# First layer's scores of both key blocks as one task, norm rows widened on TensorE, the last norm's centring beside its root

## The chip, the cores and the metric

The kernel runs on all 8 NeuronCores of one Trainium2 chip. The batch of 16 sequences is split, two sequences to a core, and no core talks to another. A core has five engines, each with its own queue of instructions that runs strictly in order: TensorE (PE in the profile; its weight loads are PEld), VectorE (DVE), ScalarE (ACT), GpSimd (POOL) and SyncE (SP), which here only starts DMAs. Engines wait for each other through semaphores. The metric is device time in microseconds (us) of the slowest core; lower is better.

## The reference

A core gets x with 2 sequences of 256 tokens and 128 features. There are two layers. Each adds an attention and a block with a mixture of experts to the residual.

```
xn = layernorm(x)
x = x + L0_attn(xn) + L0_ffn(xn)
xn = layernorm(x)
x = x + L1_attn(xn) + L1_ffn(xn)
```

- `L0_attn`: 16 heads of 8 features. The score of query l and key r is `q_l . (k_r + dist_emb[clip(r - l, -64, 8) + 64]) / sqrt(8)`, then softmax, values, output weights.
- `L0_ffn`: `n = norm(xn)*g1 + be1`, `x1 = xn + n + n @ mix_w + mix_b`, a second norm, a router over 8 experts, the two best weighted by their probability, each expert `silu(n @ w1 + b1) @ w2 + b2`, plus the residual x1.
- `L1_attn`: a plain attention with 16 heads.
- `L1_ffn`: an attention of its own, `out1 = norm(xn + attention)*ln1_g + ln1_b`, a router, two of 8 experts (gelu), and at the end `norm(out1 + sum of experts)*ln2_g + ln2_b`.

## The kernel before

There are no loops at run time that matter: the program is one long list of small tasks for each engine. The table `ORDER` (lines 84 to 167) holds for each of SP, PE, ACT, DVE and POOL the names of its tasks in the order in which that engine runs them, such as `scores.3` or `up.12`; the part after the dot is the task's number. Each task waits for the semaphores of what it reads and of the buffers it overwrites. What stands behind a waiting task on its engine waits too.

Tasks that the change and the prediction speak of, in the order of the program:

- Loads are started by SP (lines 441 on) and by ACT (lines 511 on) before the tasks. `rows` holds biases and norm gains that every partition needs; its first five rows (`FIRST_ROWS`) are loaded with one DMA that copies them to all 128 partitions. `spread_once` is a 0/1 matrix, made on the host.
- `var_x`, `norm_x`, `root` (DVE, DVE, POOL): mean and variance, then 1/sqrt on POOL (line 715), then the normed rows. `turn_x` (PE) transposes them, `take_x` (ACT) copies the transpose out of PSUM. `var_n1`, `norm_n1`, `turn_n1` do the same for the block's first norm; `gain_n1` is on POOL.
- `q`, `k`, `v` (PE): projections of the first layer, two halves each; `high_q` and `high_k` (ACT) take the rounded parts, `q_low` and `k_low` (DVE) the rests.
- `spread` (PE) repeats the queries for the relative part and `mask_spread` (DVE) masks them into `qx`; `mask` (POOL, line 741) makes `qm`, the queries of one head at a time. `place` (POOL, lines 771 and 775) clears `vz`, which only the second layer reads. `copy_wk`, `far`, `spread_copy` (POOL) lay out the key weights, the far distances' keys and the spread matrix.
- `scores` (PE, lines 876 to 917): 32 tasks, one for each of 16 units (sequence, heads, half tile of queries) and each of two key blocks of 128. Each does two products of rounded numbers (float32r, line 903), up to two more of those for far keys (line 910), and up to four near blocks of 16 queries in full precision (line 916, two PE instructions to a product). Two PSUM buffers `score[0]` and `score[1]` are used in turn.
- Behind them, for each unit: `partial_max` for each key block, `minus_max` (DVE), `turn_max` (PE), `shift` (POOL, line 751), `subtract` (PE), `exp` (ACT), then `values` and `divide`.
- `up` and `down` (PE): the experts' products, `hidden` and `tanh` (ACT), `silu` and `add` (DVE).
- At the passage between two attentions of the second layer: `turn_x.3`, then `qk.4` (PE, line 1003) projects the queries and keys of attention 4, `high.4` (ACT) and `low.4` (DVE) split them, SP's `put.4` writes them to DRAM and `copies.4` reads them back in another layout; `most.16` (PE, line 1017) is the first product that needs them.
- `fill.N` (PE): N products whose result nobody reads.
- `var_acc`, `root`, `norm_acc`, `store`: the last norm of a sequence and its store.

## Time and profile before

| what | value |
|---|---|
| three runs | 283.22, 283.96, 280.69 us; median 283.22 us |
| the profiled execution | 282.46 us |
| its slowest core, core 5, first to last instruction | 280.7 us |
| PE busy | 257.7 us (92% of the span) |
| DVE, ACT, POOL busy | 189.9, 157.8, 62.2 us (68%, 56%, 22%) |
| mean granted TensorE clock of the cores | 0.981 to 0.990 |

All times of the trace below are of core 5, in us from the start of its span; 1.8 us of the execution lie outside the span. A busy PE counts fills too. A row of the time line has the start, the time from the first start to the last end, the engine, the line, what is written from what, the shapes and the count; in brackets the engine's idle time before it and what ended it. The granted clock (PEclk) is 1.00 at 2.4 GHz and 0.50 at 1.2 GHz.

### The profile page before, as it was taken

How to read it: one execution, taken by the hardware profiler on the slowest of the kernel's cores; microseconds unless marked ns; L12 is line 12 of the kernel's file. 1: busy time of each engine (PE TensorE's matmuls, PEld its weight loads, DVE VectorE, ACT ScalarE, POOL GpSimd, SP SyncE). 2: the span in 40 equal slices, each digit the busy share in tenths (PEclk: the TensorE clock that was granted, in tenths of full speed). 3: DMA queues.
4: the chain of work that ended last, by engine and by line, in shares of the span. 5: the costliest groups of instructions: out<-in, count | busy, mean ns of one | idle time of the engine just before them, and what ended most of it. 6: DMA issues, size and time to landing. Idle time of an engine off the chain costs nothing.

```text
span 280.7 us, 6295 instructions; the slowest of 8 cores (276.3 to 280.7 us)
## 1 busy us (share of the span) xinstructions
PE 257.7 (92%) x2387; PEld 216.9 (77%) x2387; DVE 189.9 (68%) x474; ACT 157.8 (56%) x309; POOL 62.2 (22%) x70
## 2 busy tenths in 40 slices
PE   6478799999999989999999999989999999999991
PEld 4367678898978879868887876777788777989990
DVE  3388998997877668798999963458887114264224
ACT  2140258472742654768427687992335999992530
POOL 6276551341552332051000020400000003000000
PEclk9889799999999999999999999999999999999998
DMA  4889898000000000045100000131300000000000
GB/s 97 251 225 278 150 289 262 2 2 0 1 2 2 0 2 0 2 154 164 60 2 19 2 21 0 77 116 75 112 4 19 21 2 2 2 0 19 4 0 19
DMA packets 13516, 17.27 MB, mean 62 GB/s; under 512 B 2016, under 2 KB 8560, under 8 KB 13488
## 3 DMA queue, kind: packets, MB, share of 16 engines
q1 hardware_dynamic: 12688, 16.50, 20.5%
q10 hardware_dynamic: 800, 0.39, 0.5%
q8 instruction: 19, 0.31, 0.5%
q14 instruction: 9, 0.07, 0.1%
HBM read 14.00 MB, written 2.36 MB: 58 GB/s over the span
## 4 chain that ended last, share of the span: by engine, by line
PE 73%; DVE 10%; DMA 6%; ACT 4%; issue 3%; SPq 1%; POOL 1%; ACTq 1%; DVEq 0%; POOLq 0%
PE up_bank L1065 13%; PE down_bank L1084 10%; PE value_bank L1084 9%; PE score L1065 6%; PE score L916 5%; PE value_bank L983 4%; DMA wv<-in_L_attn_Wv 3%; PE small L848 3%; PE score L1017 3%; PE score L957 3%; PE value_bank L976 3%; PE score L1031 2%; PE score L903 2%; DVE pm L1276 2%; PE small L840 2%
## 5 line engine op out<-in xcount | busy, mean ns | idle before, releaser
L593 ACT ACTIVATE probs<-score 128x1024 f32<-128x1024 f32 x48 | 47.7, 1023 | 17.8 <-PE score L957 13.7
L1065 PE MATMUL up_bank<-hidT,w 128*128 128x256 f32 x176 | 46.9, 389 | 0.8 <-ACT half_up L568 0.4
L1316 DVE TENSOR_REDUCE most<-score 128x4 f32<-128x1024 f32 x32 | 38.1, 1221 | 5.3 <-PE score L1017 3.8
L715 POOL TENSOR_TENSOR rstd<-ve,half 128x2 f32<-128x2 f32 x12 | 8.6, 720 | 148.6 <-DVE ve L1216 148.5
L568 ACT ACTIVATE half_up<-up_bank,half_b 128x256 f32<-128x256 f32 x64 | 26.9, 474 | 24.4 <-PE up_bank L1065 22.1
L1065 PEld LDWEIGHTS up_bank<-hidT,w 128*128 128x128 f32 x176 | 30.2, 190 | 6.3 <-ACT half_up L568 1.8
L1084 PE MATMUL down_bank<-w,hT 128*128 128x128 f32 x256 | 32.9, 277 | 0.0
L1084 PE MATMUL value_bank<-w,hT 128*128 128x128 f32 x256 | 32.8, 277 | 0.0
L1084 PEld LDWEIGHTS down_bank<-w,hT 128*128 128x128 f32 x256 | 31.1, 192 | 1.5 <-issue 0.2
L1084 PEld LDWEIGHTS value_bank<-w,hT 128*128 128x128 f32 x256 | 30.9, 192 | 1.1
L1395 DVE SCALAR_TENSOR_TENSOR hT<-tanh_up,half_up 128x512 f32<-128x512 f32 x32 | 22.4, 705 | 3.7 <-ACT tanh_up L576 2.9
L1276 DVE TRANSPOSE_TENSOR_REDUCE pm<-score 128x16 f32<-128x512 f32 x32 | 22.1, 704 | 3.8 <-PE score L916 1.9
L751 POOL TENSOR_TENSOR shift<-nm,const 16x512 fp32r<-16x512 f32 x16 | 17.2, 1078 | 32.6 <-DVE nm L1289 32.3
L916 PE MATMUL score<-qx,toep 128*128 128x128 f32 x168 | 22.7, 275 | 0.0
L576 ACT ACTIVATE tanh_up<-half_up 128x512 f32<-128x512 f32 x32 | 20.2, 632 | 1.0
L916 PEld LDWEIGHTS score<-qx,toep 128*128 128x128 f32 x168 | 20.8, 191 | 0.0
L570 ACT ACTIVATE hT<-up_bank,b 128x256 f32<-128x256 f32 x24 | 10.0, 470 | 17.1 <-PE up_bank L1065 17.1
L1065 PE MATMUL score<-hidT,w 128*128 128x256 f32 x80 | 19.0, 381 | 0.0
L741 POOL TENSOR_TENSOR qm<-qs,const 128x1024 fp32r<-128x1024 f32 x8 | 16.0, 2003 | 9.6 <-PE score L916 9.2
L570 ACT ACTIVATE hT<-score,b 128x256 f32<-128x256 f32 x40 | 15.9, 485 | 3.9 <-PE score L1065 3.9
L983 PE MATMUL value_bank<-probs,vz 128*32 128x128 f32 x512 | 17.3, 276 | 0.2 <-DVEq L1419 0.2
L1065 PEld LDWEIGHTS score<-hidT,w 128*128 128x128 f32 x80 | 14.5, 191 | 1.8 <-issue 0.2
(174 smaller groups left out, 415.0 us busy)
## 6 DMA issues: line engine op xcount, KB each, us to landing
w<-in_L_ffn_w SPq DMA_DIRECT2D x2, 1024.0 KB, 11.5
w<-in_L_ffn_We SPq DMA_DIRECT2D x2, 1024.0 KB, 12.0
by_head<-halves SPq DMA_DIRECT2D x4, 512.0 KB, 2.9
ks<-by_head SPq DMA_DIRECT2D x12, 128.0 KB, 2.7
qs<-by_head SPq DMA_DIRECT2D x12, 128.0 KB, 2.7
qs<-mostT SPq DMA_DIRECT2D x4, 128.0 KB, 2.6
rows<-in_rows SPq DMA_DIRECT2D x1, 448.0 KB, 6.4
rows<-in_rows SPq DMA_DIRECT2D x1, 320.0 KB, 9.5
```

The source lines that it names most:

```text
L568: last = act.activation(half_up[:, i % 2, ft % 2, :], src, ACT.Identity, scale=0.5, bias=half_b1[:, at])
L570: last = act.activation(hT[:, e % HIDDEN, ft, :], src, ACT.Gelu, bias=b1[:, 1, at])
L576: act.activation(tanh_up[:, i % 2, :, :], half_up[:, i % 2, :, :], ACT.Tanh).then_inc(tanh_done.sem, 1)
L593: act.activation(probs[:, x % KEPT, :], src[:, :], ACT.Exp, scale=SCALE).then_inc(probs_ready.sem, 1)
L751: pool.tensor_tensor(shift[0:16, k % 2, :, :], nm[:, k % 2, :].unsqueeze(1).broadcast_to((16, 16, 32)), const[0:16, EYE16:EYE16 + 16].unsq ...
L916: last = pe.matmul(view[:, :, m * RHO:(m + 1) * RHO], toep[:, at:at + P], qx[:, s // T % 2, :, l0:l0 + RHO], start=False, stop=True, skip_ ...
L983: last = pe.matmul(values_out[GD * n:GD * (n + 1), 0:P], vz[:, att % 2, kb, u, PAIR * (z % G) + e, :], p[:, at:at + P], start=u == kb == 0 ...
L1065: last = pe.matmul(hidden_bank(i)[:, (ft % 2) * L:(ft % 2 + 1) * L], w1[:, layer_of(f), e, ft * P:(ft + 1) * P], hidT[:, f % B, :], start= ...
L1084: last = pe.matmul(down_out[place][:, t * D:(t + 1) * D], hT[:, e % HIDDEN, ft, t * P:(t + 1) * P], w2[:, layer_of(f), e, ft, :], start=ft ...
L1276: last = v.tensor_reduce(pm[:, k % 2, kb * 16:(kb + 1) * 16], score_of(("scores", k))[:, kb * UH * U:(kb + 1) * UH * U].rearrange("p (b c) ...
L1316: v.tensor_reduce(most[:, att % 2, :, PAIR * jp:PAIR * jp + PAIR, g].rearrange("p t e -> p e t"), score_of(("most", m)).rearrange("p (e t ...
L1395: v.scalar_tensor_tensor(hT[:, e % HIDDEN, 2 * pair:2 * pair + 2, :], tanh_up[:, i % 2, :, :], 1.0, half_up[:, i % 2, :, :], ALU.add, ALU. ...
```

## The change

1. `scores.k` is now one task for both key blocks of unit k, 16 tasks instead of 32. It does the rounded products and the far keys of both blocks first, then the near blocks of both. The signal for a block comes when its last product is done.
2. The first five rows are loaded once, as one row of 640 numbers on one partition. `widen_rows.0` on PE (behind nine fills, ahead of `turn_x.0`) multiplies a column of ones with them, and `take_rows.0` on ACT (ahead of `take_x.0`) copies the result from PSUM into `rows`. The load of `cols` moves from ACT's queue to SP's, ahead of this row.
3. The host's `spread` matrix and its load are gone; `spread_copy` on POOL makes it from the identity, in two copies of 32 partitions.
4. At the end `centre_acc` multiplies (sum - mean) with the gain while POOL works out the root, and `norm_acc` is one pass of (that times root) + residual.
5. `ORDER` is another table throughout. The number of fills goes from 31 to 28.

```diff
-            def scores(i):
-                k, kb = divmod(i, T)
+            def scores(k):
...
-                for group in range(PAIR):
-                    last = pe.matmul(view[:, group * GH:(group + 1) * GH, :],
...
-                for m in blocks:
...
-                last.then_inc(scores_ready.sem, 1)
+                last, places = [None] * T, []
+                for kb in range(T):
...
+                    for group in range(PAIR):
+                        last[kb] = pe.matmul(view[:, group * GH:(group + 1) * GH, :],
+                                             ks[:, att % 2, PAIR * heads + group, kb * P:(kb + 1) * P],
+                                             qm[:, s % 2, group, :, u * U:(u + 1) * U], start=group == 0, stop=False,
+                                             skip_group_check=True)
+                    for lo, hi in ((0, near[0]), (near[1], U)):
...
+                    places.append((kb, view, range(near[0] // RHO, near[1] // RHO)))
+                if not len(places[0][2]):
+                    last[0].then_inc(scores_ready.sem, 1)
+                for kb, view, blocks in places:
+                    for m in blocks:
...
+                        last[kb] = pe.matmul(view[:, :, m * RHO:(m + 1) * RHO], toep[:, at:at + P],
...
+                    if kb == 0 and len(blocks) and len(places[1][2]):
+                        last[0].then_inc(scores_ready.sem, 1)
+                if len(places[1][2]):
+                    last[1].then_inc(scores_ready.sem, 1)
+                elif len(places[0][2]):
+                    last[0].then_inc(scores_ready.sem, 2)
+                else:
+                    last[1].then_inc(scores_ready.sem, 1)
...
+            load(sp, cols_loaded, cols[:, :], a["cols"])
+            load(sp, rows_loaded, rows_once[:, :], a["rows"][0:FIRST_ROWS].rearrange("(o r) d -> o (r d)", o=1))
             load(sp, mix_loaded, mixw[:, :], a["L0_ffn_mix_w"])
-            load(sp, rows_loaded, rows[:, 0:FIRST_ROWS, :], a["rows"][0:FIRST_ROWS].partition_broadcast(P))
...
-            load(act, cols_loaded, cols[:, :], a["cols"])
-            load(act, spread_loaded, spread_once[:, :], a["spread"])
...
+                elif what == "take_rows":
+                    act.wait_ge(rows_widened, 1)
+                    act.activation(rows[:, 0:4, :], score[0][:, 512:1024].rearrange("p (r d) -> p r d", r=4), ACT.Copy)
+                    act.activation(rows[:, 4, :], down_bank[:, 0:D], ACT.Copy).then_inc(rows_ready, 1)
...
+                elif what == "widen_rows":
+                    pe.wait_ge(rows_loaded, counts[rows_loaded])
+                    one = ones[0:1, :].bitcast(f32)
+                    pe.matmul(score[0][:, 512:1024], one, rows_once[:, 0:4 * D], start=True, stop=True)
+                    pe.matmul(down_bank[:, 0:D], one, rows_once[:, 4 * D:], start=True, stop=True).then_inc(rows_widened, 1)
...
+                elif what == "centre_acc":
+                    g = rows[:, ROWS.index("L1_ffn_ln2_g"), :]
+                    for t in range(T):
+                        last = v.scalar_tensor_tensor(n1[:, b, t, :], acc[:, b, t, :], mv[:, t, 0:1], g, ALU.subtract, ALU.mult)
+                    link(last)
                 elif what == "norm_acc":
-                    link(norm(tiles(acc[:, b]), n1[:, b]))
-                    link(v.tensor_tensor(n1[:, b], n1[:, b], row("L1_ffn_ln2_g"), ALU.mult))
-                    v.tensor_tensor(batch(i), res[:, b], n1[:, b], ALU.add).then_inc(out_ready.sem, 1)
+                    done[rstd_ready] += 1
+                    v.wait_ge(rstd_ready, done[rstd_ready])
+                    for t in range(T):
+                        last = v.scalar_tensor_tensor(batch(i)[:, t, :], n1[:, b, t, :], rstd[:, t:t + 1], res[:, b, t, :],
+                                                      ALU.mult, ALU.add)
+                    last.then_inc(out_ready.sem, 1)
```

The table's effect is shown at three places. The first is POOL right behind the clearing of its buffers at the start. The row `rstd` is `root`. Before:

```order
L705 MEMSET gT 128x256
L715 ISA
L715 TENSOR_TENSOR rstd<-ve,half 128x2
L729 COPY wk<-wk_once 128x512
L715 TENSOR_TENSOR rstd<-ve,half 128x2
L781 CAST far_keys<-far 128x256
L784 TENSOR_TENSOR far_keys<-far,far_keys 32x256
L802 CAST spread<-spread_once 64x512
```

The same place of the changed kernel, up to the second `root`:

```order
L707 MEMSET gT 128x256
L773 MEMSET vz 128x2048
L777 MEMSET vz 128x4x8 x2
L806 CAST spread<-eye 32x512 x2
L731 COPY wk<-wk_once 128x512
L717 ISA
L717 TENSOR_TENSOR rstd<-ve,half 128x2
L783 CAST far_keys<-far 128x256
L786 TENSOR_TENSOR far_keys<-far,far_keys 32x256
L717 TENSOR_TENSOR rstd<-ve,half 128x2
```

The clearing of `vz`, the two spread copies and the copy of the key weights now stand ahead of the first root, and the far keys ahead of the second.

The second place is PE at its first projections (`wq`, `wk`, `wv` name q, k and v). Before:

```order
L840 MATMUL small<-eye,xn 128x128 x2
L945 MATMUL score<-shift,ones 128x512 x2
L856 MATMUL score<-xT,wq 128x256 x2
L848 MATMUL small<-wv,xT 128x128 x2
L856 MATMUL score<-xT,wk 128x256 x2
L840 MATMUL small<-eye,n 128x128 x2
L856 MATMUL up_bank<-xT,wk 128x256 x2
```

The same place of the changed kernel:

```order
L1179 MATMUL score<-rows_once,ones 128x512
L1180 MATMUL down_bank<-rows_once,ones 128x128
L845 MATMUL small<-eye,xn 128x128 x2
L958 MATMUL score<-shift,ones 128x512 x2
L861 MATMUL score<-xT,wq 128x256 x2
L861 MATMUL score<-xT,wk 128x256 x2
L861 MATMUL up_bank<-xT,wk 128x256 x2
L845 MATMUL small<-eye,n 128x128 x2
```

The widening stands ahead of the first transpose, and v is gone from between q and k (it now comes behind the first `subtract`).

The third place is PE between `turn_x.3` and `qk.4`. Before, the last twelve of its rows, up to `qk.4` (`wqk`); five more, from `turn_x.3` on, lie ahead of them:

```order
L848 MATMUL small<-wv,xT 128x128 x2
L995 MATMUL down_bank<-eye,pv 128x128
L1102 MATMUL down_bank<-eye 128x128 x2
L995 MATMUL down_bank<-eye,pv 128x128
L983 MATMUL value_bank<-probs,vz 32x128 x16
L840 MATMUL small<-eye,ao 128x128 x2
L1031 MATMUL score<-qs,ks 128x256 x8
L995 MATMUL down_bank<-eye,pv 128x128
L848 MATMUL small<-wo,aoT 128x128 x2
L1102 MATMUL down_bank<-eye 128x128
L1031 MATMUL score<-qs,ks 128x256 x4
L1003 MATMUL small<-xT,wqk 128x256 x2
```

The changed kernel from `turn_x.3` to behind `qk.4`:

```order
L845 MATMUL small<-eye,xn 128x128 x2
L1008 MATMUL down_bank<-eye,pv 128x128
L1044 MATMUL score<-qs,ks 128x256 x8
L1016 MATMUL small<-xT,wqk 128x256 x2
L1008 MATMUL down_bank<-eye,pv 128x128
L996 MATMUL value_bank<-probs,vz 32x128 x16
L1044 MATMUL score<-qs,ks 128x256 x8
```

Two rows, one of `turn_values` and one of two `score` tasks, now lie between the transpose and `qk.4`, instead of fifteen.

## Rows read from the trace of the kernel before

**Rows 1.** Windows of core 5: stretch, length, PE PEld DVE ACT POOL busy, PEclk, DMA, GB/s

```profile
0.00:35.00 35.00, 24.98 (x119) 19.42 (x120) 22.92 (x57) 8.27 (x15) 20.04 (x31) 0.90 0.79 200
35.00:274.00 239.00, 231.94 (x2267) 196.96 (x2265) 163.77 (x407) 149.20 (x293) 41.52 (x38) 1.00 0.14 42
...
170.00:190.00 20.00, 17.50 (x234) 13.67 (x224) 8.93 (x42) 17.00 (x32) 3.09 (x4) 1.00 0.20 68
```

**Rows 2.** Time line of PE at the start: q.0, v.0, k.0, first scores

```profile
7.67 1.10 PE L856 MATMUL score<-xT,wq 128*128 128x256 f32 x4
...
12.21 1.05 PE L848 MATMUL small<-wv,xT 128*128 128x128 f32 x4 [3.43 <-DMA wv<-in_L_attn_Wv]
13.05 1.91 PE L856 MATMUL score<-xT,wk 128*128 128x256 f32 x4
...
22.46 0.40 PE L903 MATMUL score<-qm,ks 128*128 128x256 f32 x2
```

**Rows 3.** Time line of POOL at the start

```profile
4.85 0.69 POOL L715 TENSOR_TENSOR rstd<-ve,half 128x2 f32<-128x2 f32 x1 [0.90 <-DVE ve L1216]
...
13.75 0.61 POOL L802 CAST spread<-spread_once 64x512 fp32r<-64x512 f32 x1
...
17.16 1.80 POOL L771 MEMSET vz<- 128x2048 f32 x1
19.02 0.36 POOL L775 MEMSET vz<- 128x32 f32 x2
```

**Rows 4.** Time line of DVE ahead of the first mask_spread

```profile
15.94 0.88 DVE L1265 SCALAR_TENSOR_TENSOR ks<-score,cols,ks 32x256 fp32r<-32x256 f32 x2 [0.98 <-ACT ks L535]
...
17.70 1.28 DVE L1216 TENSOR_SCALAR ve<-mv 128x2 f32<-128x2 f32 x1
19.02 0.69 DVE L1250 TENSOR_TENSOR qx<-small,const 128x512 f32<-128x512 f32 x1
```

**Rows 5.** Issues of DMAs: queue, count, KB each, median us from issue to landing

```profile
toep<-in_toep SPq DMA_DIRECT2D x1, 248.0 KB, 9.3
...
wq_once<-in_L_attn_Wq SPq DMA_DIRECT2D x1, 64.0 KB, 2.8
...
cols<-in_cols ACTq DMA_DIRECT2D x1, 8.0 KB, 6.7
```

**Rows 6.** Time line of ACT: two copies out of PSUM, 512 columns in all

```profile
15.00 0.84 ACT L535 ACTIVATE ks<-score,cols 128x256 fp32r<-128x256 f32 x2 [5.28 <-PE score L856]
```

**Rows 7.** Time line of PE: rounded pairs, first and last behind full precision

```profile
23.51 0.49 PE L903 MATMUL score<-qm,ks 128*128 128x256 f32 x2
...
35.24 0.48 PE L903 MATMUL score<-qm,ks 128*128 128x256 f32 x2
35.56 0.40 PE L910 MATMUL score<-qm,far_keys 128*128 128x256 f32 x2
35.79 0.40 PE L903 MATMUL score<-qm,ks 128*128 128x256 f32 x2
...
118.18 0.58 PE L903 MATMUL score<-qm,ks 128*128 128x256 f32 x2
```

**Rows 8.** Time line of PE from turn_x.3 to most.16

```profile
168.31 0.44 PE L840 MATMUL small<-eye,xn 128*128 128x128 f32 x2
...
176.04 1.13 PE L1003 MATMUL small<-xT,wqk 128*128 128x256 f32 x4
...
187.17 1.33 PE L1102 MATMUL down_bank<-eye 128*128 128x128 f32 x10
190.02 0.51 PE L1017 MATMUL score<-ks,qs 32*128 32x256 f32 x8 [1.52 <-DMA qs<-by_head]
```

**Rows 9.** Time line of SP's queue: put.4

```profile
178.92 0.33 SPq L476 DMA_DIRECT2D by_head<-halves  x1
```

**Rows 10.** Time line of DVE at the end: the last norm_acc

```profile
276.53 0.60 DVE L1223 TENSOR_SCALAR n<-acc,mv,rstd 128x128 f32<-128x128 f32 x2 [0.55 <-POOL rstd L715]
...
277.62 0.42 DVE L1504 TENSOR_TENSOR X<-res,n 128x256 f32<-128x256 f32 x1
```

More of the change, by code:

```diff
@@ L86 @@
     "tensor": """
-        fill.10 turn_x.0 fill.2 q.0 v.0 k.0 turn_n1.0 k.1 q.1 spread.0 spread.1 fill.3 spread.2 fill.1 spread.3 fill.1
-        mix.0 fill.2 scores.0 scores.1 spread.4 scores.2 scores.3 turn_max.0 spread.5 turn_max.1 spread.6 subtract.0
-        subtract.1 spread.7 scores.4 scores.5 turn_x.1 scores.6 scores.7 turn_hid.0 values.0 k.2 turn_max.2 up.0
-        turn_values.0 up.1 subtract.2 logits.0 up.2 turn_max.3 scores.8 v.1 up.3 subtract.3 scores.9 up.4 turn_n1.1
-        values.1 turn_max.4 up.5 mix.1 scores.10 down.0 q.2 subtract.4 scores.11 down.1 down.2 up.6 turn_max.5 scores.12
@@ L117 @@
-        down.60 down.61 down.62 down.63 turn_ao.5 o.5
+        fill.9 widen_rows.0 turn_x.0 fill.2 q.0 k.0 k.1 turn_n1.0 q.1 spread.0 spread.1 fill.3 spread.2 fill.1 spread.3
+        fill.1 mix.0 fill.1 scores.0 scores.1 spread.4 turn_max.0 spread.5 fill.3 subtract.0 v.0 turn_max.1 spread.6
+        scores.2 turn_hid.0 subtract.1 up.0 spread.7 scores.3 logits.0 up.1 turn_max.2 values.0 up.2 turn_max.3
+        subtract.2 turn_x.1 turn_values.0 up.3 subtract.3 q.2 up.4 values.1 scores.4 scores.5 turn_gates.0 down.0 down.1
@@ new lines @@
+        subtract.10 turn_max.11 up.15 b2.0 scores.12 subtract.11 down.14 down.15 turn_max.12 scores.13 turn_hid.1
+        values.5 subtract.12 up.16 turn_max.13 logits.1 scores.14 turn_x.2 turn_values.5 subtract.13 qk.2 up.17
+        scores.15 up.18 qk.3 turn_max.14 values.6 up.19 turn_max.15 v.2 up.20 turn_values.6 v.3 subtract.14 subtract.15
+        up.21 turn_gates.1 most.0 most.1 values.7 up.22 b2.1 most.2 most.3 down.16 down.17 down.18 down.19 most.4 most.5
+        up.23 down.20 down.21 up.24 most.6 most.7 down.22 up.25 turn_values.7 down.23 up.26 turn_ao.1 most.8 most.9
@@ L166 @@
-        add_o.5 norm_acc.3
+        var_x.0 norm_x.0 var_n1.0 norm_n1.0 bias0.0 q_low.0 k_low.0 k_low.1 mask_spread.0 mask_spread.1 mask_spread.2
+        mask_spread.3 add_mix.0 q_low.1 var_x1.0 partial_max.0 partial_max.1 mask_spread.4 minus_max.0 partial_max.2
+        mask_spread.5 partial_max.3 take_v.0 norm_x1.0 mask_spread.6 minus_max.1 var_x.1 partial_max.4 partial_max.5
+        norm_x.1 mask_spread.7 silu.0 partial_max.6 take_logits.0 minus_max.2 partial_max.7 silu.1 minus_max.3 router.0
@@ L167 @@
+        choose.3 centre_acc.2 norm_acc.2 add.24 add_b2.3 add.25 add.26 add.27 add.28 add.29 add.30 add.31 var_acc.3
+        add_o.5 centre_acc.3 norm_acc.3
     """,
     "gpsimd": """
[L169 to L171 removed]
@@ L172 @@
-        root.7 clear.4 root.8 clear.5 gain_hid.2 root.9 gain_hid.3 root.10 root.11
+        place.0 spread_copy.0 copy_wk.0 root.0 far.0 root.1 mask.0 gain_n1.0 half_b1.0 mask.1 root.2 mask.2 shift.0
+        shift.1 root.3 mask.3 shift.2 shift.3 root.4 mask.4 shift.4 shift.5 clear.2 mask.5 shift.6 gain_n1.1 shift.7
+        shift.8 mask.6 shift.9 mask.7 shift.10 shift.11 root.5 shift.12 root.6 shift.13 clear.3 shift.14 shift.15 root.7
+        clear.4 root.8 clear.5 gain_hid.2 root.9 gain_hid.3 root.10 root.11
@@ L185, in score_users @@
     for what, i in work("tensor"):
-        if what == "scores" and i % T == 0:
-            found.append((what, i // T))
+        if what == "scores":
+            found.append((what, i))
         elif what in ("most", "score"):
@@ L1093, in _ @@
                 if what == "fill":
-                    if ("scores", 3) not in begun:
+                    if ("scores", 1) not in begun:
                         fill(i, score[1][:, 512:1024])
@@ L1534, in constants @@
     return c
-def spreads():
-    import numpy as np
-    row, col = np.arange(2 * GD)[:, None] % GD, np.arange(P)[None, :] % HD
-    return np.concatenate([row == h * HD + col for h in range(GH)], axis=1).astype(np.float32)
 def kernel(**inputs):
```

194 lines of the change are left out of this document (89 added, 105 removed).

## The prediction, made before the changed kernel was run

> **What bounds the kernel now.** I read the busy times by stretch first. From 35 to 274 us PE is busy for 231.94 of 239 us at full clock, so all its standing in these 239 us is 7.1 us [rows 1]. There the kernel is bound by PE: less work on PE, or a wait of PE closed, shortens it; work taken from another engine doesn't. In the first 35 us PE is busy for 24.98 us, stands for 10.0 us, and its mean clock is 0.90 [rows 1]. The end, behind PE's last products, is a chain of short steps on DVE and POOL. So I read three places more closely: the start, engine by engine; the passage around 170 to 190 us; and the end. The whole table of orders is new, but the sum of PE's work is not, so I price what I can follow and keep the rest for the range.
>
> **The start: 2.0 us gained.** Two effects pull against each other.
>
> Lost: on POOL the first root starts at 4.85, and POOL has been free since 4.85 - 0.90 = 3.95 [rows 3]. Now the clearing of vz (1.80 + 0.36), two spread copies and the copy of wk stand ahead of it. A spread copy of half the partitions and the same columns I price like the old one, 0.61, and wk, with twice the partitions of that and as many columns, alike [rows 3]. That is 2.16 + 3 x 0.61 = 4.0, so the root starts at about 8.0 instead of 4.85, some 3.2 later. The ISA row ahead of the root ran before inside POOL's idle 0.90, so it costs 0 to 0.9 more; I take it near 0 since nothing of it is seen. xn, turn_x, take_x and q.0 all follow: q.0 starts at 7.67 + 3.2 = 10.9 [rows 2].
>
> Gained: v.0 stood between q.0 and k.0, and PE waited 3.43 us there for the load of wv; k.0 came at 13.05 [rows 2]. Now k.0 follows q.0. Before, PE had stood ahead of v.0, and the same four products took 1.91 in k.0 against 1.10 in q.0 [rows 2]: half clock after the stand. In the changed kernel PE stands ahead of turn_x, so I give the half clock to q.0: 10.9 + 1.9 = 12.8 for k.0's start, and about 1.1 for k.0 itself, as the clock comes back. k.0 ends near 13.9 instead of 14.96, a lead of 1.0.
> Then DVE: between k_low.0's end (15.94 + 0.88 = 16.82) and the first mask_spread (19.02) lay var_x.1, 2.2 us, of which one tiny instruction took 1.28 while POOL cleared vz (17.16 to 18.96) [rows 3, 4]. Now var_x.1 comes later and k_low.1 (0.88) stands there: 1.3 more. That makes 2.3; I take 2.0 for the wait of k_low.1 on its own products. The first scores, at 22.46 before [rows 2], then start near 20.5. Behind them PE has nearly always work, so I let the lead stay.
>
> Bounds: 4.0 gained, if no product at half clock (0.9) and the shorter chains behind the first scores (root, masks and maxima are ordered anew) give some 1.1 more; 0.4 lost, if the loads are late (rival 1).
>
> The widened rows cost PE 640 columns (1.10 for q.0's 512 columns, so 1.4) and ACT two copies (0.84 for 512 columns, so 1.05) [rows 2, 6]. With the row landed by 7.5 they end before turn_x's result at about 10, so they cost nothing; the cover is the root's delay. Without it they stand ahead of take_x with their full 2.4. The single row is 2.5 KB in place of 320 KB, and spread's load is gone too; toep, behind both, took 9.3 us [rows 5]. Both should land earlier, so I take the second root, now behind far.0 and so behind toep, as not delayed.
>
> One row speaks against this: cols, 8 KB, took 6.7 us to land, more than twice the 2.8 of the 64 KB of wq_once [rows 5], and cols now stands ahead of the row on SP's queue. The Trainium skill, "DMA: Bandwidth & Descriptors", section "Specifications", asks for at least 512 B in a piece for full rate and says that below it the engine reads, modifies and writes; cols has 64 B to a partition. The trace agrees in the direction (6.7 against 2.8), though cols also flew among the 320 KB. By that rule the row lands late, and the start is that of rival 1.
>
> **Scores: 1.0 us gained.** The number of products is the same. But a pair of rounded products takes 35.56 - 35.24 = 0.32 behind a transpose in full precision, and 35.79 - 35.56 = 0.23 behind another rounded pair [rows 7]. Each turn from full precision to rounded costs some 0.09 us of PE. Of the 32 old tasks 19 begin behind full precision, the first at 23.51, the last at 118.18 [rows 7], since the second block mostly follows the first one's near blocks; in the new order 8 of 16 do (1, 4, 5, 9, 12 to 15). 11 x 0.09 = 1.0, in a stretch that PE bounds. Bounds: 0, if the extra is hidden by weight loads elsewhere, and 1.5.
>
> **The passage: 2.0 us gained.** From turn_x.3 (168.31) to most.16 (190.02) are 21.7 us; most.16 waited 1.52 us for the copies after a fill of ten products of 1.33 [rows 8]. From 170 to 190 PE is busy for 17.50 of 20, so it stands for 2.5 [rows 1], and the 24 fill products, at 0.133 each, are 3.2: 5.7 us are of no use. The chain that ends last is qk.4 (176.04) to put.4 (178.92) to the copies' landing [rows 8, 9]. In the new order qk.4 comes behind two rows instead of fifteen, some 5.5 us earlier against turn_x.3, but high.4 stands behind exp.25 on ACT, about 1 us. So put.4 and the landing come 4.5 earlier, 17.2 after turn_x.3. v.4, v.5, up.33 and turn_values.15 (about 2.5 us of PE) now follow most.16, so PE has 21.7 - 5.7 - 2.5 = 13.5 of work to fill 17.2: 3.7 without use instead of 5.7. Gain 2.0; bounds 0 (ACT's exps set the pace) and 4.
>
> **The end: 0.75 us gained.** DVE stood 0.55 for the root until 276.53, then did three passes, the first of 0.60, and ended at 277.62 + 0.42 = 278.04 [rows 10]. Now the centring, priced like the pass of 0.60, starts when DVE is free at 275.98 and ends near 276.65, 0.12 behind the root, and one pass of 0.60 ends at 277.29. Bounds 0.5 and 0.9.
>
> **The sum.** 2.0 + 1.0 + 2.0 + 0.75 = 5.75. Against the profiled execution's own 282.46 that gives 276.7; the three runs' median of 283.22 stands 0.76 higher, and from it the sum gives 277.5. I take 277.0. The other edits cost nothing that I can see: two issues fewer on ACT are ahead of a table load that is hidden, and one more on SP delays loads that nothing waits for.
>
> **Rivals.**
>
> 1. The start gives nothing. The row, started at about 2.2, lands after cols' 6.7 at 8.9, and with 1.4 and 1.05 take_x comes at 11.4 instead of 10.3: start 0.9 gained. Or toep still takes 9.3 from a start at 3.6: 12.9, with far.0's two steps 13.9, and the second root holds bias0 and q_low.0 behind it on DVE by about 2.4: start 0.4 lost. For it: cols' row; against it: 445 KB fewer in flight. Time 283.2 - 3.75 - 0.3 = 279.2. The rule on small pieces, cited above, leads here.
> 2. The change doesn't do what it says: the turn to rounded products was hidden, ACT sets the passage, and rival 1 holds. Only the end is left, and half a microsecond: 282.
> 3. Slower: the block's signal comes late. The other block's rounded and far pairs (0.23 to 0.32 each) now lie ahead of the first block's near products, and the first maximum can start up to 0.55 later. If maximum, turn, shift and subtract of each unit end in a wait of PE, 16 x 0.55 = 8.8 are added: 277.5 + 8.8 = 286.3. It decides from about 11 of 16 units on. For it: the chain is long, over four engines. Against it: PE stands for only 7.1 of 239 us, and DVE is busy for 163.77 of 239 [rows 1], so such chains are hidden behind the experts' products.
> 4. Better: no half clock at the start, its bound of 4.0, and the passage closed to its bound: 277.0 - 3.5 = 273.5.
>
> **How the numbers follow.** Forecast 0.50 (its own range 275 to 279), rival 1 0.20, rival 2 0.11, rival 3 0.09, rival 4 0.10. A measurement of this kernel can tell about 1% from no change: 280.4 to 286.0. Faster: forecast, rivals 1 and 4, 0.80; within 1%: rival 2, 0.11; slower: rival 3, 0.09. The range from 273.5 to 282 takes in all but rival 3 and the tails.
>
> **What would show it.** The first root on POOL near 8.0 and PE's wait for wv gone; first scores near 20.5; the row landed before 7.5 and toep before 9; a rounded pair behind a rounded pair at 0.23 and about 11 fewer at 0.32; from turn_x.3 to most.16 some 17 us, with PE waiting less than 4; the last pass on DVE ended 0.8 behind the last root instead of 1.5. Wrong would be: turn_x held by the widening; PE standing more than 9 us between 35 us and its last products; or a first scores no earlier than 22.

## The result, and the profile after

The changed kernel is slower by 0.85%: 283.78 us median against 281.38 us, each of 20 runs; the ratio is 1.0085, 95% interval 1.0067 to 1.0103, so +2.4 us where 5.75 less were forecast. Executions with one die at a lower clock are left out of every comparison here; the experiments e11, e13 and e16 have no others, e7, e8 and e18 have two each, e2 and e6 three.

The windows of the changed kernel's slowest core, core 7, in the three stretches of [rows 1] (the same columns):

```profile
0.00:35.00 35.00, 25.81 (x106) 19.36 (x107) 21.44 (x50) 8.10 (x16) 18.87 (x30) 0.83 0.81 223
35.00:274.00 239.00, 233.31 (x2273) 198.49 (x2273) 164.25 (x412) 150.78 (x294) 43.42 (x40) 0.99 0.13 37
170.00:190.00 20.00, 17.69 (x241) 12.22 (x239) 11.06 (x38) 17.34 (x30) 3.10 (x4) 0.91 0.34 112
```

In the first 35 us the granted clock is 0.83 in place of 0.90, and PE does 106 instructions in place of 119. From 35 us on it stands a little less than before (239 - 233.31 = 5.7 in place of 7.1), but some of that time runs at half clock.

The start. PE's time line on core 7, to be held against [rows 2]:

```profile
6.12 1.15 PE L1179 MATMUL score<-rows_once,ones 1*128 1x512 f32 x2
...
10.48 0.66 PE L845 MATMUL small<-eye,xn 128*128 128x128 f32 x2 [2.98 <-DVE xn L1243]
...
11.79 1.96 PE L861 MATMUL score<-xT,wq 128*128 128x256 f32 x4
13.54 1.91 PE L861 MATMUL score<-xT,wk 128*128 128x256 f32 x4
15.24 1.63 PE L861 MATMUL up_bank<-xT,wk 128*128 128x256 f32 x4
...
22.24 0.71 PE L905 MATMUL score<-qm,ks 128*128 128x256 f32 x4
```

and POOL's on the same core, to be held against [rows 3]:

```profile
4.10 1.81 POOL L773 MEMSET vz<- 128x2048 f32 x1
5.97 0.36 POOL L777 MEMSET vz<- 128x32 f32 x2
6.39 1.27 POOL L806 CAST spread<-eye 32x512 fp32r<-32x512 f32 x2
7.72 0.61 POOL L731 COPY wk<-wk_once 128x512 f32<-128x512 f32 x1
8.41 0.69 POOL L717 TENSOR_TENSOR rstd<-ve,half 128x2 f32<-128x2 f32 x1
```

The wait for wv is gone, and the widening is over before the transpose can start. But POOL works without a gap up to the root at 8.41, PE stands 2.98 us for xn, and then not only q.0 but k.0 and k.1 run at half clock: 1.96, 1.91 and 1.63 for what takes 1.10 at full (the granted clock is 0.50 from 11.5 to 15.2 us). The first scores come at 22.24, no earlier than the 22.46 of [rows 2].

That comparison flatters the change, because core 5 of the profiled execution of before, the slowest, was not like the others. The same place on core 3 of that execution:

```profile
7.63 1.10 PE L856 MATMUL score<-xT,wq 128*128 128x256 f32 x4
9.60 0.71 PE L848 MATMUL small<-wv,xT 128*128 128x128 f32 x4 [0.87 <-DMA wv<-in_L_attn_Wv]
10.15 1.03 PE L856 MATMUL score<-xT,wk 128*128 128x256 f32 x4
...
19.69 0.63 PE L903 MATMUL score<-qm,ks 128*128 128x256 f32 x2
```

PE waited 0.87 us for wv here; over the cores other than core 5 this wait is between 0 and 1.64, on core 5 alone 3.43. So I took milestones of PE from the traces of all eight cores of a kernel; medians in us:

| | before | changed | roots first (e1) | late root (e17) | e10 | e15 |
|---|---|---|---|---|---|---|
| first scores | 19.7 | 21.3 | 19.5 | 21.8 | 20.4 | 19.5 |
| turn_x.2 | 112.8 | 114.6 | 114.1 | 115.1 | 113.3 | 112.2 |
| turn_x.3 to most.16 | 21.4 | 16.9 | 16.5 | 21.2 | 15.9 | 15.7 |
| turn_x.3 to score.16 | 47.0 | 46.0 | 45.7 | 46.8 | 44.8 | 44.6 |

e1, e17, e10 and e15 are experiments of the next section. Each column is one execution, and two executions differ: e10 has the start of the kernel before unchanged, and its first scores lie 0.7 later.

Seven cores of before began their scores between 18.9 and 20.1, all eight of the changed kernel between 20.75 and 22.24. At turn_x.2 the changed kernel is 1.8 behind, 112.8 to 114.6. That this is the same delay the table does not show: in e1 the first scores are back at 19.5, and turn_x.2 still stands at 114.1. The profiled execution of the changed kernel took 282.38 us, 1.4 under its median, that of e1 282.62, 1.5 over its median of 281.1, so what the start is worth in time has to be read from the runs, not from these two columns.

The loads themselves landed sooner, as forecast. Issues of core 7, in the form of [rows 5]:

```profile
toep<-in_toep SPq DMA_DIRECT2D x1, 248.0 KB, 4.1
...
cols<-in_cols SPq DMA_DIRECT2D x1, 8.0 KB, 3.7
```

against 9.3 and 6.7 on core 5 of before. Over all cores toep took 5.9 to 9.3 before and 3.5 to 4.1 in the changed kernel, cols 3.9 to 6.7 and 3.7 to 4.4. Core 5 was the odd one here too.

The passage, PE's time line on core 7, to be held against [rows 8]:

```profile
169.79 0.44 PE L845 MATMUL small<-eye,xn 128*128 128x128 f32 x2
...
171.17 1.13 PE L1016 MATMUL small<-xT,wqk 128*128 128x256 f32 x4
...
186.69 0.69 PE L1030 MATMUL score<-ks,qs 32*128 32x256 f32 x8
...
190.25 1.35 PE L1115 MATMUL down_bank<-eye 128*128 128x128 f32 x10 [1.25 <-issue]
```

most.16 stands 16.9 behind turn_x.3 in place of 21.7. But nine fills and a stand of 1.25 now come behind most.17, and part of most.16 runs at half clock (0.69 in place of 0.51). What moved there is paid for behind it: from most.16 to score.16 the changed kernel takes 29.0 in the median of the cores, the kernel before 25.6.

The end, first the root on POOL, then DVE, to be held against [rows 10]:

```profile
276.46 0.69 POOL L717 TENSOR_TENSOR rstd<-ve,half 128x2 f32<-128x2 f32 x1 [25.49 <-DVE ve L1236]
```

```profile
276.79 0.62 DVE L1523 SCALAR_TENSOR_TENSOR n<-acc,mv,rows 128x128 f32<-128x128 f32 x2
277.44 0.62 DVE L1529 SCALAR_TENSOR_TENSOR X<-n,rstd,res 128x128 f32<-128x128 f32 x2
```

The last pass ends at 278.06, 0.91 behind the root's end (277.15); before it was 278.04 - 276.53 = 1.51 [rows 10].

One part of the 2.4 us lies in no span. Over all executions the slowest core's span has a median of 280.6 in the changed kernel; in before, with 21 executions beside the first experiments, it is 279.4. That is 1.2. The other 1.0 is the distance between the time and that span, 2.8 in place of 1.8. It is 2.6 in e1, too, and 1.8 in e10, e12, e15 and e17. The traces don't show where it lies, and it stays open.

### The profile page after: what moved, and what is told of

Same layout as the page of the kernel before. It is cut to its first block, busy times and chain, and to the rows that moved or that the text cites. A ratio compares the mean times of both kernels' runs of the same rounds, so it can differ in the third digit from the quotient of the medians.

```text
span 279.8 us, 6295 instructions; the slowest of 8 cores (277.7 to 280.3 us)
## 1 busy us (share of the span) xinstructions
PE 259.4 (93%) x2386; PEld 217.3 (78%) x2386; DVE 189.1 (68%) x474; ACT 159.1 (57%) x311; POOL 62.8 (22%) x71
## 4 chain that ended last, share of the span: by engine, by line
PE 68%; DVE 13%; DMA 6%; POOL 4%; issue 3%; ACT 2%; SPq 2%; DVEq 1%; POOLq 0%; ACTq 0%
PE up_bank L1078 11%; PE down_bank L1097 10%; PE value_bank L1097 10%; PE score L1078 6%; PE score L922 4%; PE small L853 3%; DMA qs<-by_head 3%; PE score L1030 3%; DMA by_head<-halves 3%; PE value_bank L996 3%; PE score L970 2%; PE score L1044 2%; SPq L485 2%; PE score L905 2%; PE value_bank L989 2%
## 5 line engine op out<-in xcount | busy, mean ns | idle before, releaser
L591 ACT ACTIVATE probs<-score 128x1024 f32<-128x1024 f32 x48 | 47.5, 1021 | 20.3 <-PE score L970 16.7
L1078 PE MATMUL up_bank<-hidT,w 128*128 128x256 f32 x176 | 48.3, 397 | 0.3 <-ACT hT L568 0.3
L1415 DVE SCALAR_TENSOR_TENSOR hT<-tanh_up,half_up 128x512 f32<-128x512 f32 x32 | 24.4, 775 | 3.9 <-ACT tanh_up L574 2.9
L753 POOL TENSOR_TENSOR shift<-nm,const 16x512 fp32r<-16x512 f32 x16 | 17.8, 1114 | 29.2 <-DVE nm L1309 28.8
L922 PE MATMUL score<-qx,toep 128*128 128x128 f32 x168 | 21.4, 275 | 0.0
L574 ACT ACTIVATE tanh_up<-half_up 128x512 f32<-128x512 f32 x32 | 20.1, 633 | 1.5 <-ACT gT L520 0.4
L568 ACT ACTIVATE hT<-score,b 128x256 f32<-128x256 f32 x40 | 15.9, 478 | 8.0 <-PE score L1078 7.8
L922 PEld LDWEIGHTS score<-qx,toep 128*128 128x128 f32 x168 | 20.1, 192 | 0.0
L743 POOL TENSOR_TENSOR qm<-qs,const 128x1024 fp32r<-128x1024 f32 x8 | 15.2, 1904 | 17.8 <-PE score L922 13.7
L1078 PE MATMUL score<-hidT,w 128*128 128x256 f32 x80 | 18.9, 381 | 0.0
```

The lines of the kernel that those rows point to most:

```text
L568: last = act.activation(hT[:, e % HIDDEN, ft, :], src, ACT.Gelu, bias=b1[:, 1, at])
L574: act.activation(tanh_up[:, i % 2, :, :], half_up[:, i % 2, :, :], ACT.Tanh).then_inc(tanh_done.sem, 1)
L591: act.activation(probs[:, x % KEPT, :], src[:, :], ACT.Exp, scale=SCALE).then_inc(probs_ready.sem, 1)
L753: pool.tensor_tensor(shift[0:16, k % 2, :, :], nm[:, k % 2, :].unsqueeze(1).broadcast_to((16, 16, 32)), const[0:16, EYE16:EYE16 + 16].unsq ...
L922: last[kb] = pe.matmul(view[:, :, m * RHO:(m + 1) * RHO], toep[:, at:at + P], qx[:, s // T % 2, :, l0:l0 + RHO], start=False, stop=True, s ...
L1078: last = pe.matmul(hidden_bank(i)[:, (ft % 2) * L:(ft % 2 + 1) * L], w1[:, layer_of(f), e, ft * P:(ft + 1) * P], hidT[:, f % B, :], start= ...
```

## The experiments

Each ratio is to the kernel before in the same call. Theory A: POOL's order delays the first root, and the start is lost. Theory B: the merged scores with rounded products first cost (the prediction's rival 3). Theory C: the second unit's maximum waits in a ring behind the first unit's subtract.

### The first root

e1 puts the roots first in the changed kernel:

```diff
-place.0 spread_copy.0 copy_wk.0 root.0 far.0 root.1 mask.0
+root.0 copy_wk.0 root.1 far.0 spread_copy.0 place.0 mask.0
```

> The changed kernel, with POOL's first tasks in the old order (root.0, copy_wk.0, root.1, far.0, spread_copy.0, and only then place.0). Theory A, the late root loses the start: q.0 moves from 11.8 to about 8.5, the half clock behind TensorE's stand ahead of turn_x.0 goes, the first scores come near 19 instead of 20.8 to 22.2, and the time falls by 2: ratio to the kernel before 1.000 to 1.003 instead of 1.0085. Theory B, the merged scores with rounded products first are what costs (rival 3): the first scores come earlier all the same, but the time stays at 1.006 to 1.0085. Theory C, the second unit's maximum waits in a ring (DVE's minus_max.1 behind take_v.0, which waits for v.0 behind subtract.0 on TensorE): the second exp moves by as much as the first, and the time falls by 2 as in A.

Measured: 0.9991 (0.9967 to 1.0014), against 1.0085: 2.7 us come back, a little more than theory A asked, and more than theory B allows. Of these, 2.2 lie in the slowest core's span (median over all executions 280.6 to 278.4). The edit of POOL's order alone is the size of the whole loss.

e17 does the reverse, the late root alone in the kernel before:

```diff
-root.0 copy_wk.0 root.1 far.0 spread_copy.0 gain_n1.0 place.0 mask.0
+place.0 copy_wk.0 root.0 root.1 far.0 spread_copy.0 gain_n1.0 mask.0
```

> The kernel before, with place.0 and copy_wk.0 ahead of root.0 on POOL and nothing else: far.0 stays behind root.1. Theory A: q.0 at 9.5 to 9.9 instead of 7.4 to 8.1 and TensorE at half clock behind its stand ahead of turn_x.0; the time goes up by 1.5 to 2.5, ratio 1.005 to 1.009. If most of the 4.1 us of e14 came from the wait for toep ahead of root.1: 1.000 to 1.004.

Measured: 1.0114 (1.0075 to 1.0153), +3.2 us. PE on core 0, where q.0 takes 2.05 behind the stand:

```profile
8.57 0.41 PE L840 MATMUL small<-eye,xn 128*128 128x128 f32 x2 [2.25 <-DVE xn L1223]
...
9.54 2.05 PE L856 MATMUL score<-xT,wq 128*128 128x256 f32 x4
...
21.80 0.63 PE L903 MATMUL score<-qm,ks 128*128 128x256 f32 x2
```

The root at 7.09 instead of some 4.8 delays q.0 by 2.0 and the first scores by 2.1 in the median. The loss is more than the 1.5 to 2.5 of theory A; the 1.1 beyond the delay of the first scores is not traced. So the cause, POOL's first tasks ahead of the root, is shown from both sides. Both edits move the clearing of vz as well as the root; what ties the loss to the root is that POOL runs without a gap up to it (to 8.41 in the changed kernel, to 7.09 here) and that PE stands for xn behind it.

e14, made ahead of it, also had far.0 ahead of root.1:

```diff
-root.0 copy_wk.0 root.1 far.0 spread_copy.0 gain_n1.0 place.0 mask.0
+place.0 copy_wk.0 root.0 far.0 root.1 spread_copy.0 gain_n1.0 mask.0
```

> The kernel before, with POOL's first tasks alone in an order like the changed kernel's: place.0 and copy_wk.0 ahead of root.0, far.0 ahead of root.1, spread_copy.0 behind. Theory A: root.0 starts near 7.1 (4.85 before), q.0 near 10.3, the first scores some 1.5 to 2.5 later than the 18.9 to 20.1 of seven cores, and the time goes up by 1.5 to 2.5: ratio 1.005 to 1.009. If the start's delay is taken up by waits further on (the wait for wv lies behind q.0): 1.000 to 1.003.

Measured: 1.0146 (1.0109 to 1.0182), +4.1, more than any theory said. POOL waits for toep ahead of far.0, on core 0 for 4.12 us, and root.1 stands behind it at 13.06. The two edits together were not the test I meant, hence e17. In the changed kernel toep lands in time for this order.

### Scores

e3 does the first block whole and then the second, inside the merged task:

```diff
-                for kb, view, blocks in places:
-                    for m in blocks:
+                    blocks = range(near[0] // RHO, near[1] // RHO)
...
+                    for m in blocks:
...
+                    last.then_inc(scores_ready.sem, 1)
```

> The changed kernel with its table, but each score task does the first block whole (rounded, far, near) and then the second, as before. By the prediction's term the 11 turns to rounded products come back with 0.09 each: 1.0 slower than the changed kernel, ratio 1.012. By theory B (rival 3, late signal of the first block) it is faster than the changed kernel by at least 1: 1.004 or less. If the order inside the task is worth nothing: 1.0085.

Measured: 1.0070 (1.0047 to 1.0094). The interval holds neither the 1.012 that would bring the forecast gain back as a loss, nor the 1.004 that would take rival 3's loss away. The order inside the task is worth nothing that can be told from the changed kernel's 1.0085. The time line of PE on core 6 for one unit, first of the changed kernel:

```profile
61.62 0.63 PE L905 MATMUL score<-qm,ks 128*128 128x256 f32 x4
62.10 1.95 PE L922 MATMUL score<-qx,toep 128*128 128x128 f32 x16
63.97 1.08 PE L989 MATMUL value_bank<-probs,vp 128*32 128x128 f32 x32
```

then of e3:

```profile
61.06 0.40 PE L904 MATMUL score<-qm,ks 128*128 128x256 f32 x2
61.30 1.05 PE L916 MATMUL score<-qx,toep 128*128 128x128 f32 x8
62.11 0.48 PE L904 MATMUL score<-qm,ks 128*128 128x256 f32 x2
62.43 1.05 PE L916 MATMUL score<-qx,toep 128*128 128x128 f32 x8
63.41 1.08 PE L976 MATMUL value_bank<-probs,vp 128*32 128x128 f32 x32
```

Both units take 2.35 us from their first product to the next task (63.97 - 61.62, 63.41 - 61.06). The second rounded pair of e3 does take 0.32 to the next row, 0.09 more than 0.23; but the eight full-precision instructions ahead of it take 0.81, where half of the sixteen above take 1.87 / 2 = 0.93. The price of the turn is given back by the neighbour row.

e2 puts all the new parts into the table of before, each merged task at the second block's place; e18 has `scores.4 v.1 up.3 subtract.3 up.4` instead, the first block's place:

```diff
-scores.8 v.1 up.3 subtract.3 scores.9 up.4
+v.1 up.3 subtract.3 scores.4 up.4
```

> All the new parts (merged scores with rounded products first, widened rows, spread from the identity, centring beside the root) in the old table of orders: each merged score task stands where the second block's task stood, widen_rows.0 ahead of turn_x.0, take_rows.0 ahead of take_x.0. Theory A and C, the table is what lost the time: the parts bring 0.6 at the end, up to 1.0 of turns to rounded products, and v.0's wait for its load (0 to 1.6 on seven cores, 3.43 on one) is gone: ratio 0.988 to 0.996. Theory B, the merged scores cost: 1.003 to 1.01, the time of the changed kernel or near it.

> As e2 (all new parts in the old table), but each merged score task stands where the first block's task stood. If the late first block cost the 15 us: 1.000 to 1.015, and TensorE's waits at turn_max for DVE's maxima, 6.2 us in e2, fall below 3. If the merging holds the other engines either way: 1.03 to 1.055.

Measured: e2 1.0548 (1.0490 to 1.0607), far outside what any theory allowed; e18 1.0224 (1.0172 to 1.0276), between its two cases. Both lose in the first layer: turn_x.2 has a median of 124.3 in e2 and 120.8 in e18. PE's waits for the maxima (us in total, times, longest), on the slowest core of before, of e2 and of e18:

```profile
PE down_bank L950 <- DVE pm L1283: 3.1, 3, 1.8
```

```profile
PE down_bank L964 <- DVE pm L1304: 6.2, 5, 2.0
```

```profile
PE down_bank L964 <- DVE pm L1304: 2.7, 4, 1.4
```

So rival 3's mechanism exists: with a block's scores late, turn_max holds PE 3.1 us longer in e2 than in before. But that is a small part of the 15 us, and in e18 these waits are no longer than in before, while 6.3 us are lost all the same. What else the old table loses with the new parts was not held apart. In the changed kernel the waits are 2.1 on this core, so its table makes room for the merged task. No run has the merging and that table apart; I had priced the merging alone.

e4 moves the second unit's maximum ahead on DVE; e7 has roots first and restores the order of that chain on PE, POOL and ScalarE too:

```diff
-partial_max.3 take_v.0 norm_x1.0 mask_spread.6 minus_max.1
+partial_max.3 minus_max.1 take_v.0 norm_x1.0 mask_spread.6
```

```diff
-turn_max.0 spread.5 fill.3 subtract.0 v.0 turn_max.1 spread.6 scores.2 turn_hid.0 subtract.1 up.0
+turn_max.0 spread.5 fill.1 turn_max.1 subtract.0 subtract.1 v.0 spread.6 scores.2 turn_hid.0 up.0
```

> The changed kernel, with DVE's minus_max.1 moved ahead of take_v.0, norm_x1.0 and mask_spread.6. Theory C: the second exp, at 36 to 38.7 in the changed kernel, comes about 3 earlier, up.0 and what follows no longer fill the gap, and the time falls by 1 to 3: ratio 0.998 to 1.005. Theories A and B: exp.1 comes earlier, the time stays within 0.5: 1.007 to 1.0085.

> The changed kernel with the roots first on POOL, and the second unit's chain as in the kernel before: turn_max.1 ahead of subtract.0 on TensorE, var_x1.0 behind minus_max.1 on DVE, its root behind shift.1 on POOL, exp.1 ahead of take_hid.0 on ScalarE. The second exp comes within 2 of the first instead of 5.5 to 7 behind. Theory C (the ring at the second unit costs TensorE's stands and half clock between 20 and 35): 1 to 2 faster than with the roots first alone, ratio 0.992 to 0.996. If the ring is hidden by the experts' products: 0.998 to 1.000.

Measured: e4 1.0088 (1.0053 to 1.0124), with exp.1 still at 35.6 to 38.9, since PE's turn_max.1 stood behind subtract.0 all the same. e7 1.0041 (0.9969 to 1.0113) from two executions; exp.1 came 2.0 to 2.5 behind exp.0, and that brought nothing measurable. Theory C, which asked for 0.992 to 0.996 of e7, falls: the second unit's late exp costs nothing that these runs can tell.

### Passage and end

e10 is the kernel before up to turn_x.3, with the new table on every engine and the new tail behind; e9 is the changed kernel up to there, with the old table behind; e5 is the kernel before with the new tail alone (point 4 of the change: the centring beside the last root). On PE and DVE, of e10 and of the tail:

```diff
-turn_x.3 turn_values.9 score.8 score.9 values.11 v.4 turn_values.10 fill.2 turn_values.11 values.12 turn_ao.2
+turn_x.3 turn_values.9 score.8 score.9 qk.4 turn_values.10 values.11 score.10 score.11 turn_values.11 values.12
...
-                    link(norm(tiles(acc[:, b]), n1[:, b]))
-                    link(v.tensor_tensor(n1[:, b], n1[:, b], row("L1_ffn_ln2_g"), ALU.mult))
...
+                        last = v.scalar_tensor_tensor(batch(i)[:, t, :], n1[:, b, t, :], rstd[:, t:t + 1], res[:, b, t, :],
+                                                      ALU.mult, ALU.add)
```

> The kernel before with its scores, loads and table up to turn_x.3, and behind it the new table and the new tail. By the prediction 2.0 and 0.75 faster: ratio 0.990. By the traces 0.4 and 0.6 faster: 0.996 to 0.997. In every kernel with the new table behind turn_x.3 so far the time lay 2.4 to 3.0 above the slowest span: if that table is what does it, 2.4 or more here, and the ratio is 0.998 to 1.001.

> The changed kernel, with the new table on every engine up to the second sequence's last transpose (turn_x.3 on TensorE, take_values.10 on ScalarE, bias1.3 on DVE, root.7 on POOL), and the table of before behind it; the parts are all new. By the prediction's term the new passage is worth 2.0: 2.0 slower than the changed kernel, ratio 1.015. By the traces, where turn_x.3 to turn_hid.3 took 66.9 before and 66.5 in the changed kernel (medians of the cores): 0 to 0.5 slower, 1.0085 to 1.010.

> The kernel before, with the last norm's centring beside the root alone. The prediction's term of 0.75, by the trace of the changed kernel 0.6: ratio 0.997 to 0.9985, the last pass on DVE ends 0.9 behind the last root. In all kernels with the new parts so far the time lies 2.6 to 3.0 above the slowest core's span instead of 1.8. If the new tail causes that, the ratio is 1.001 and the difference is 2.6 or more; if not, it stays at 1.8.

Measured: e10 0.9944 (0.9912 to 0.9975), 1.6 us faster; e9 1.0106 (1.0038 to 1.0174); e5 0.9993 (0.9940 to 1.0047), which can't tell 0.6 from nothing. e9's interval holds the changed kernel's 1.0085 as well as the 1.015 of the prediction's term, so for the passage there only the traces are left. PE in e10 on core 3:

```profile
165.43 0.44 PE L840 MATMUL small<-eye,xn 128*128 128x128 f32 x2
...
180.67 0.51 PE L1017 MATMUL score<-ks,qs 32*128 32x256 f32 x8
184.03 1.35 PE L1102 MATMUL down_bank<-eye 128*128 128x128 f32 x10 [1.09 <-issue]
```

Here most.16 runs at full clock (0.51), and turn_x.3 to score.16 takes 44.8 in the median. In the changed kernel it takes 46.0, and six of its eight cores fall to half clock between 180 and 190; in before none did, in e10 two. So the passage brought about 2 up to score.16 behind the old first part (47.0 to 44.8). Behind the new one it brought 0.5: e9, with the same first part and the old passage, takes 46.4. Behind score.16 the new order gives 0.5 back (score.16 to turn_hid.3: 20.1 before and in e9, 20.5 in the changed kernel and e10), as b2.2 and down.40 moved there. In the changed kernel that takes back the whole gain: turn_x.3 to turn_hid.3 is 66.5 there and in e9.

e8 has roots first and takes the nine fills behind most.17 away:

```diff
-turn_values.15 fill.5 most.18 most.19 fill.2 up.34 turn_ao.3 fill.2 up.35
+turn_values.15 most.18 most.19 up.34 turn_ao.3 up.35
```

> The changed kernel with the roots first on POOL, and without the nine fills that now stand behind most.17 in the last passage (18 instructions of 0.133, and 1.25 of standing ahead of the first). If they only stand in the way: 2.4 to 3.6 faster than with the roots first alone, ratio 0.987 to 0.991, and from most.16 to score.16 some 26 instead of 29. If they only fill a wait for the copies or for DVE's maxima: TensorE stands there instead, the ratio stays at 0.998 to 1.000, or goes up if the clock halves there.

Measured: 1.0068 (0.9998 to 1.0137) from two executions, so the time is inconclusive. The windows from 185 to 195 us, of core 1 and then of core 4, show both answers in one execution:

```profile
185.00:195.00 10.00, 8.15 (x27) 5.87 (x28) 6.28 (x12) 3.57 (x11) 0.00 (x0) 0.53 0.22 65
```

```profile
185.00:195.00 10.00, 8.48 (x61) 6.72 (x62) 8.42 (x24) 5.12 (x15) 0.00 (x0) 1.00 0.23 66
```

PE was busy for much the same time; core 1, at half clock, did 27 instructions and core 4, at full clock, 61. From most.16 to score.16 they took 32.4 and 27.6 us, with the fills 29. The time counts the slowest core.

### Loads

e6 is the kernel before with the new loads alone; e13 (the same edit as e11) is roots first with the widening behind the transpose:

```diff
-fill.9 widen_rows.0 turn_x.0 fill.2 q.0
+fill.10 turn_x.0 widen_rows.0 q.0
```

> The kernel before with its table, and the new loads alone (five rows loaded once and widened on TensorE, cols on SP's queue, spread from the identity); scores and tail as before. If the loads are worth what the trace of the kernel before says over all cores (v.0 waited for wv 0 to 1.64 on seven cores, 3.43 on one), the slowest cores gain about 1: ratio 0.995 to 0.998, and q.0 stays near 8. If the widening holds turn_x.0 and take_x.0, q.0 comes at 9.5 or later and the ratio is 1.000 or more. If the loads cause the larger distance between time and span: 2.6 or more instead of 1.8.

> The same edit as e11: the changed kernel with the roots first on POOL, widen_rows.0 behind turn_x.0, take_rows.0 behind take_x.0. If the widening ahead of turn_x.0 held q.0: first scores at 17 to 20, and 0.5 to 1.5 faster than the roots first alone: ratio 0.994 to 0.998. If TensorE's slow rate in the first 12 us or DVE behind it sets the first exp: 0.999 as before that edit.

Measured: e6 1.0047 (0.9990 to 1.0103), from three executions: no gain by the loads alone is seen. q.0 came at 8.4 to 10.3, where it is at 7.6 to 8.1 in before. The same in e1, on core 5 and then on core 3:

```profile
5.80 1.12 PE L1179 MATMUL score<-rows_once,ones 1*128 1x512 f32 x2
...
8.37 1.10 PE L861 MATMUL score<-xT,wq 128*128 128x256 f32 x4 [0.40 <-ACT xT L520]
```

```profile
6.12 2.07 PE L1179 MATMUL score<-rows_once,ones 1*128 1x512 f32 x2
...
9.89 2.00 PE L861 MATMUL score<-xT,wq 128*128 128x256 f32 x4
```

Where the root isn't late, the widening and its copies do hold turn_x.0 and take_x.0. e11, e13 and e16 (e10 with v.0 behind q.1) give no time to compare: e13's ratio of 1.0546 says nothing of its edit, and e16's question, whether the loads are worth more than moving v.0, stays open. Cores 3 to 5 of e13 begin their scores at 16.4 to 16.7, but exp.0 comes at 27.9 to 28.2, where cores of before that began at 18.9 to 19.7 had it at 27.6 to 28.6. What holds it is seen in e1 on core 5, which began its scores at 16.84; DVE first and then PE:

```profile
17.85 1.99 DVE L1226 TENSOR_TENSOR x<-x,xn 128x256 f32<-128x256 f32 x1
...
23.17 1.49 DVE L1303 TENSOR_TENSOR pm<-pm 128x16 f32<-128x16 f32 x1
```

```profile
24.80 0.27 PE L963 MATMUL down_bank<-eye,pm 128*16 128x128 f32 x1 [3.50 <-DVE pm L1303]
```

PE waits 3.50 us for the first maximum: DVE has x1 and its variance ahead of it. The sum for x1 in the first row takes 1.99, beside a mask on POOL from 17.67 to 19.56; on core 3 of before, with no mask beside it, it took 0.46.

### The better version

e15 (the same kernel as e12) keeps before's scores and its table up to turn_x.3, takes the new loads with the widening behind turn_x.0, and the new table and tail behind:

```diff
-fill.10 turn_x.0 fill.2 q.0 v.0 k.0
+fill.10 turn_x.0 widen_rows.0 q.0 v.0 k.0
...
-copy_wq.0 take_x.0 high_q.0
+copy_wq.0 take_x.0 take_rows.0 high_q.0
```

> Scores as before (block by block, 32 tasks) and the table of before up to turn_x.3, with the new loads and the widening behind turn_x.0 and take_x.0; behind turn_x.3 the new table, and the new tail. If the loads are worth the wait for wv (0 to 1.64 on seven cores, 3.43 on one) and the passage and tail what the traces show (0.4 and 0.6): 1.5 to 2.0 faster than before, ratio 0.993 to 0.995, faster than either kernel. If time and span lie 2.6 apart with the new table behind turn_x.3, 0.996 to 0.998.

> The same kernel as e12: scores block by block and the table of before up to turn_x.3 with the new loads and the late widening, the new table and tail behind: ratio 0.992 to 0.996, faster than either kernel.

Measured: e12 0.9939 (0.9892 to 0.9985), e15 0.9911 (0.9878 to 0.9944): 2.5 us faster than before and some 5 faster than the changed kernel. Against e10 the gain by the loads is not proven, as the intervals overlap.

## Why the prediction was wrong, step by step

- **The start is the step that failed**, in "The start: 2.0 us gained". Its mechanics held on one side: the root came at 8.41 (forecast 8.0), the row and toep landed early, the wait for wv was gone, and rival 1 fell. The gain of 1.0 at k.0 rested on the wait of 3.43 [rows 2], which was the odd one of eight cores: the others waited 0 to 1.64, so a typical core had little to gain and 3.2 to lose. Read from core 3 instead, the same working says that k.0's end goes from 10.15 + 1.03 = 11.2 to 13.9: a loss. The second miss is of size, "I give the half clock to q.0" alone: on core 7 it lasted over q.0, k.0 and k.1, and q.0 came at 11.79 instead of 10.9. What the runs showed in its place: the first scores come 1.6 later instead of 2.0 earlier, and the late root costs 2.7 in the changed kernel (e1) and 3.2 in the old one (e17).
- **Scores: mis-read.** "Each turn from full precision to rounded costs some 0.09 us of PE" is true of a row's start to the next, and worth nothing for a unit: 2.35 us both ways (e3). The count was off as well: in the trace of before 16 of the 32 tasks begin behind a product in full precision, not 19. The term of 1.0 is 0 as far as e3 can tell.
- **The passage: right in mechanism, too large in what stays.** The landing was forecast at 17.2 behind turn_x.3 and came at 16.9. The gain of 2.0 up to score.16 is there behind the old first part (47.0 to 44.8); in the changed kernel it is 0.5 (e9 against it), and 0.5 behind score.16 takes that back. What was mis-sized is the work put behind most.16: taken as 2.5, it makes that stretch 3.4 longer (25.6 to 29.0). I hadn't counted the nine fills that now stand behind most.17 with the stand ahead of them (the changed table has 29 fills in all, not 28). A half clock on six of eight cores, where e10 has it on two, goes with the later most.16 (16.9 in place of 15.9).
- **The end: right, and a bit small.** 0.91 behind the root instead of the forecast 0.8, so about 0.6 gained instead of 0.75. No run held it apart in the time: e5 was inconclusive.
- **The sum.** In the slowest core's span the late root costs 2.2 (e1), the scores nothing, the passage gives 0 to 0.5 and the end 0.6. That makes +1.1 to +1.6 in place of -5.75, and +1.2 was measured there. The other 1.0 lies outside the span; no term of the prediction stood for it, and its cause stays open. It is also why the changed kernel with the roots first is as slow as before in time (e1, 0.9991), although its span is 1.0 shorter (279.4 to 278.4). The widening in front of q.0 and DVE's work ahead of the first maximum are seen in the rows of e1; their prices were not held apart.
- **Rival 3** had the right sign for another reason. Its wait is 3.1 us in e2 and not seen in e18 or in the changed kernel, and the order inside the task, which makes the signal late, costs nothing there (e3). Rival 2 would have been near for two terms, but it had no loss in it. Rival 4's sum is 0.5 short: its two bounds add 2.0 + 2.0, which gives 273.0.
- **The rule cited at cols** ("DMA: Bandwidth & Descriptors", "Specifications", of the Trainium skill, on pieces under 512 B) led to rival 1. The trace does not bear out the late row: the pieces of cols are as small as before, and it landed in 3.7 to 4.4 on all cores. The 6.7 that spoke for it was core 5's again; the other cores of before show 3.9 to 5.6.

## What to carry to other kernels

Read a wait on every core before you price it: the slowest core of one execution is slow for a reason of its own, and a wait that only it has is not what the change removes. Here the steps put ahead of the first short chain cost their length at the first transpose, and then the half clock of the matmuls behind the stand. Work that only the second layer reads belongs behind that chain: moving a few tasks in one list of POOL was worth the whole loss. Price an instruction's turn by a whole unit of work, start to start, not by one row. And when work is moved behind a wait, fills included, count what it adds there.
